# The first layer of a hybrid block batch by batch: routing in four parts, the scatter spread, keys before queries, elu summed in PSUM

### What is the reference?

```python
def softmax_kernel_feats(data, proj, is_query):        # H, DH, M = 16, 64, 64
    data_dash = einsum('bnhd,md->bnhm', data * dn, proj)
    diag = sum(square(data), -1, keepdims=True) * (dn * dn) / 2.0
    mx = max(data_dash, -1, keepdims=True) if is_query else max(data_dash)
    return ratio * (exp(data_dash - diag - mx) + EPS_KERN)
def encoder(x, ...):                                    # first layer
    q, k, v = x @ Wq, x @ Wk, x @ Wv
    qf, kf = softmax_kernel_feats(q, proj, True), softmax_kernel_feats(k, proj, False)
    kv = einsum('bnhm,bnhd->bhmd', kf, v)
    attn = einsum('bnhm,bhmd->bnhd', qf, kv) / einsum('bnhm,bhm->bnh', qf, sum(kf, 1))[..., None]
    out1 = layernorm(x + attn @ Wo, ln1_g, ln1_b)
    return layernorm(out1 + elu(out1 @ W1 + b1) @ W2 + b2, ln2_g, ln2_b)   # DFF = 512
def mixture(x):                                         # 160 experts, 128 -> 64 -> 128
    probs = sigmoid(x @ router_w.T + expert_bias)
    top_w, top_idx = top_k(probs, 8)                    # top_w normalised, times 2.5
    return sum over the 8 experts of top_w * expert(x) + shared_expert(x)
```

### Which lines change?

- Attention, feed-forward part and routing run for each of the four batches in turn. Routing of a half is done in two parts; the second resumes from saved counts, so that slots of the first part stay as they are.
- A batch's 64 scatters are spread over the next batch's stages: 3 a key tile, 2 a query tile, 3 times 4 in the feed-forward part, 4 times 3 in the routing. Only the last batch's 64 are left for the expert stage. In the second layer's softmax attention the two a diagonal step become one or two at every step.
- In attention keys and values come first; a query tile then goes through features, weighing, transposing and projecting in one loop, two tiles behind one another. The constant in the features is added by ScalarE; VectorE's sum for the denominator loses one operation.
- The feed-forward weights are loaded once, with the first gain and offset folded into them. For elu, exp (limited to 1) and relu are no longer added on GpSimd: both are multiplied by W2 and summed in PSUM, with the constant -1 folded into the bias.
- In every routing stage, of both layers, the shared expert moves from the end to beside the choice of experts.
- The inverse square root takes three steps instead of four.

```diff
 BPH = BATCH // HALVES
-SEND_WITH_QUERIES, SEND_WITH_KEYS, SEND_IN_TAIL, SEND_BEFORE_FFN, SEND_A_MASK = 2, 36, 1, 8, 2
+SEND_A_KEY_TILE, SEND_A_QUERY_TILE, SEND_IN_FFN, SEND_IN_ROUTE = 3, 2, 4, 3
+SEND_A_STEP = (1, 2, 1, 1, 2, 1, 1, 2, 1, 1, 2, 1)
...
+    for _ in range(3):
         dve.drain()
...
+            pe.wait_ge(ffn_landed, 160)
+            pe.wait_ge(folded, 2)
+            for c in range(FFC):
+                nc.tensor.matmul(psw[:, 0, c:c + 1], F.w1[:, c * P:(c + 1) * P], offset1[:], start=True, stop=True)
+            for c in range(FFC):
+                last = nc.tensor.matmul(psw[:, 1, 0:DM], G.ones[:], F.w2[:, c, :], start=(c == 0), stop=(c == FFC - 1))
+            last.then_inc(ffn_summed, 1)
             pe.wait_ge(row_ready, 1)
...
+
+            for t in range(TPB):
+                pool.wait_ge(k_squared, t + 1)
                 if send:
-                    send(SEND_WITH_KEYS)
-                weigh(b)
+                    send(SEND_A_KEY_TILE)
+            fold_squares(0)
+            fold_squares(1)
+            pool.wait_ge(ksum_ready, 1)
+            for t in range(TPB):
+                weigh(t)
+                if send:
+                    send(SEND_A_QUERY_TILE)
+                if t + 2 < TPB:
+                    fold_squares(t + 2)
...
+            pe.wait_ge(cleared, 2)
+            for t in range(TPB):
+                if t:
+                    values(t, 0)
+                key(t)
+                if t:
+                    values(t, 1)
+                key_dash(t)
+                if t:
+                    add_kv(t - 1)
+                else:
+                    values(0, 0)
+                    values(0, 1)
+            query(0)
+            query_dash(0)
+            add_kv(TPB - 1)
+            query(1)
+            spread_sums()
+            fold_output()
+            query_dash(1)
+            query(2)
+            for t in range(1, TPB + 2):
+                if t + 1 < TPB:
+                    query_dash(t + 1)
+                if t >= 3:
+                    project(t - 3)
+                if t >= 2:
+                    turn(t - 2)
+                if t + 2 < TPB:
+                    query(t + 2)
+            project(TPB - 1)
 
...
+            def query_features(t):
+                act.wait_ge(q_arg, t + 1)
+                if t >= KEPT_Q:
+                    act.wait_ge(qs_ready, t - KEPT_Q + 1)
+                nc.scalar.activation(qe[:, t % KEPT_Q, :], arg[:, t % 2, :], ACT.Exp).then_inc(q_exp, 1)
+                act.wait_ge(q_exp, t + 1)
+                nc.scalar.activation(qe[:, t % KEPT_Q, :], qe[:, t % KEPT_Q, :], ACT.Identity, bias=eps[:]).then_inc(q_ready, 1)
...
+            def normalise(t):
+                dve.wait_ge(prod_ready, t + 1)
+                nc.vector.reduce_sum(den[:], prod[:, t % 2, :].rearrange(heads, k=MF), AX.X).then_inc(prod_taken, 1)
+                nc.vector.drain()
+                nc.vector.reciprocal(inv[:], den[:])
+                nc.vector.drain()
+                if t >= 2:
+                    dve.wait_ge(qT_done, 2 * t - 2)
+                nc.vector.tensor_tensor(qs[:, t % 2, :].rearrange(heads, k=MF), qe[:, t % KEPT_Q, :].rearrange(heads, k=MF),
+                                        bc(inv[:], MF), ALU.mult).then_inc(qs_ready, 1)
+
...
+                    query_peak(t)
+                    query_argument(t)
+                normalise(t - 2)
+                if t >= 4:
+                    add_out(t - 4)
+            add_out(TPB - 2)
+            add_out(TPB - 1)
...
+            def down(u):
+                for c in range(FFC):
+                    for part, ready in ((high, up_taken), (low, low_ready)):
+                        pe.wait_ge(ready, FFC * u + c + 1)
+                        for t in range(PER):
+                            last = nc.tensor.matmul(psY[:, u, t * DM:(t + 1) * DM], part[:, u, c, t * P:(t + 1) * P], F.w2[:, c, :],
+                                                    start=(c == 0 and part is high and t == 0), stop=(c == FFC - 1 and part is low),
+                                                    skip_group_check=True)
+                last.then_inc(down_done, 1)
+
+            turn(0)
+            up(0)
+            turn(1)
+            up(1)
+            down(0)
+            down(1)
...
+            def squash(u, c):
+                act.wait_ge(up_done, FFC * u + c + 1)
+                nc.scalar.activation(low[:, u, c, :], psH[:, c, :], ACT.Exp, bias=F.b1[:, c:c + 1]).then_inc(exp_done, 1)
+                nc.scalar.activation(high[:, u, c, :], psH[:, c, :], ACT.Relu, bias=F.b1[:, c:c + 1]).then_inc(up_taken, 1)
...
+            def shared(u):
+                if u:
+                    pe.wait_ge(hs_ready, u)
+                nc.tensor.matmul(ps_hi[0:INTER, 1, :], wgs[:], xnT[:, u * HALF:(u + 1) * HALF], start=True, stop=True).then_inc(up_shared, 1)
+                pe.wait_ge(hs_ready, u + 1)
+                if u >= 2:
+                    pe.wait_ge(shared_taken, u - 1)
+                for t in range(4):
+                    last = nc.tensor.matmul(ps_hi[:, 2 + u % 2, t * DM:(t + 1) * DM], hs[:, u % HS, t * P:(t + 1) * P], wds[:],
+                                            start=True, stop=True)
+                last.then_inc(shared_done, 1)
+
...
                 nc.vector.tensor_scalar(extra[:], count, -1.0, 0.0, ALU.add, ALU.max)
                 nc.vector.drain()
-                nc.vector.tensor_copy(ends[:, 0, :], extra[:])
+                if resumed:
+                    nc.vector.tensor_tensor(more[:], extra[:], G.old_extra[:], ALU.subtract)
+                    nc.vector.drain()
...
+                if resumed:
+                    nc.vector.tensor_tensor(older[:], number_f[:], G.old_tiles[:], ALU.subtract)
+                    nc.vector.drain()
+                    nc.vector.tensor_scalar(delta[:], delta[:], G.old_tiles[:], None, ALU.add)
+                    nc.vector.tensor_scalar(ends[:, 1 - now, :], ends[:, now, :], older[:], 0.0, ALU.is_le, ALU.add, accum_out=owner[:])
+                else:
+                    nc.vector.tensor_scalar(ends[:, 1 - now, :], ends[:, now, :], number_f[:], 0.0, ALU.is_le, ALU.add, accum_out=owner[:])
                 nc.vector.drain()
                 nc.vector.tensor_scalar(delta[:], delta[:], float(P), None, ALU.mult)
-                nc.vector.tensor_scalar(owner[:], owner[:], float(EXPERTS - 1), None, ALU.min).then_inc(owner_ready, 1)
...
                 within = ps_lo[:].rearrange("p a (b e) -> p (a b) e", b=2)[:, :, 0:EXPERTS]
-                nc.vector.scalar_tensor_tensor(over, within, PICKED + P, delta[:].unsqueeze(1).to_broadcast([P, TPB, EXPERTS]),
+                early = G.old_delta if resumed else delta
+                nc.vector.scalar_tensor_tensor(over, within, PICKED + P, early[:].unsqueeze(1).to_broadcast([P, TPB, EXPERTS]),
                                                ALU.is_ge, ALU.mult)
+                if resumed:
+                    nc.vector.tensor_tensor(key, within, more[:].unsqueeze(1).to_broadcast([P, TPB, EXPERTS]), ALU.is_ge)
+                    nc.vector.drain()
+                    nc.vector.tensor_tensor(key, key, delta[:].unsqueeze(1).to_broadcast([P, TPB, EXPERTS]), ALU.mult)
+                    nc.vector.drain()
+                    nc.vector.tensor_tensor(over, over, key, ALU.add)
                 nc.vector.drain()
...
             norm()
             dve.wait_ge(made, 1)
             dve.wait_ge(router_landed, 32)
             nc.vector.tensor_copy(number_f[:], number[:])
             nc.vector.tensor_scalar(share[:], column[0:1, :], 1.0 / PER_EXPERT, None, ALU.mult).then_inc(share_ready, 1)
-            for w in range(2):
+            for w in range(WINDOWS):
                 add_bias(w)
-            for w in range(2):
+            for w in range(WINDOWS):
                 choose(w)
+                for u in (2 * w, 2 * w + 1):
+                    add_shared(u)
             plan()
-            for w in range(2):
+            for w in range(WINDOWS):
                 find_places(w)
-                if w == 0:
+                if w == 0 and last_part:
                     write_owners()
                 order_weights(w)
-            add_shared()
-
-
...
 
         @block.gpsimd
         def _(pool):
-            scatter(TPH * TOPK)
+            scatter(TPH * TOPK - scatter.sent)
             pool.wait_ge(S.scattered[1], 16 * TPH * TOPK)
...
-                    for i, e in enumerate(DIAGONAL):
-
-                        q0 = STEPS[e][2]
-                        tile = pT[:, e % KEPT, :, q0:q0 + P]
-
+                    for e in range(len(STEPS)):
                         pool.wait_ge(e_taken, ((b * GB + g) * len(STEPS) + e + 1) * HG + BANKS)
-                        nc.gpsimd.affine_select(out=tile, in_=tile, compare_op=ALU.is_ge, fill=0.0, base=0,
-                                                pattern=[[0, HG], [1, P]], channel_multiplier=-1).then_inc(masked, 1)
```

(174 more changed lines are left out.)

716 lines of the change are left out of this document (306 added, 410 removed).

### Where does the old version spend its time?

One profiled execution on the slowest core, in us unless ns is written; L12 is line 12 of the kernel. 1 busy time (PEld: TensorE's weight loads), 2 busy tenths in 40 slices (PEclk: granted clock), 3 DMA queues, 4 the chain that ended last, 5 costly groups with the idle time before them and its releaser, 6 DMA issues. The chain is left out here.

```text
span 3561.8 us, 40647 instructions
## 1 busy us (share of the span) xinstructions
PE 2151.4 (60%) x13775; PEld 1251.8 (35%) x13775; DVE 1572.7 (44%) x3823; ACT 1112.1 (31%) x2082; POOL 1280.0 (36%) x1320
## 2 busy tenths in 40 slices
PE   6879537685534049466588883598884207856600
PEld 3355423343422036344333432243322105534400
DVE  6565675362663001133667656666636101113333
ACT  0324212232220047334244351134441006633400
POOL 0121314362524720444034342024441670144375
PEclk9989767787765579777678675567875558977855
DMA  6500000000451147455412100311107416755521
GB/s 264 220 1 1 10 3 20 20 24 20 93 106 57 57 149 255 151 169 174 140 33 50 33 25 15 97 38 52 37 26 141 109 62 200 228 154 162 175 70 48
DMA packets 162245, 328.69 MB, mean 92 GB/s; under 512 B 32022, under 2 KB 44054, under 8 KB 157430
## 3 DMA queue, kind: packets, MB, share of 16 engines
q1 hardware_dynamic: 129276, 258.96, 24.6%
q0 software_dynamic: 32768, 67.17, 6.6%
HBM read 168.14 MB, written 157.48 MB: 91 GB/s over the span
## 5 line engine op out<-in xcount | busy, mean ns | idle before, releaser
L829 POOL DMA_INDIRECT g_xs<-slots_out,g_place x256 | 242.5, 947 | 525.0 <-DMA slots_out<-n_y 185.7
L804 POOL DMA_INDIRECT slots_in<-r_xs,g_place x256 | 246.5, 963 | 247.1 <-POOLq L89 164.1
L829 POOL DMA_INDIRECT r_xs<-slots_out,g_place x256 | 242.1, 946 | 142.8 <-DVE g_x L842 72.7
L804 POOL DMA_INDIRECT slots_in<-g_xs,g_place x256 | 249.5, 975 | 83.1 <-issue 67.4
L1298 DVE COPY n_staged_w<-wgd 128x192 f32 x256 | 51.4, 263 | 493.0 <-PE n_psY L1240 396.9
L1298 DVE COPY m_staged_w<-wgd 128x192 f32 x256 | 51.6, 264 | 484.4 <-PE m_psY L1240 400.8
L1739 DVE TENSOR_REDUCE B_peak<-B_psM 128x1 f32<-128x512 f32 (+3 forms) x384 | 194.1, 552 | 105.4 <-PE B_psM L1602 67.4
L1739 DVE TENSOR_REDUCE b_peak<-b_psM 128x1 f32<-128x512 f32 (+3 forms) x384 | 193.5, 552 | 96.2 <-PE b_psM L1602 66.7
L1720 ACT ACTIVATE b_pT<-b_psE 128x512 f32<-128x512 f32 (+3 forms) x384 | 162.9, 494 | 220.1 <-PE b_psE L1615 209.8
L1720 ACT ACTIVATE B_pT<-B_psE 128x512 f32<-128x512 f32 (+3 forms) x384 | 162.2, 494 | 193.0 <-PE B_psE L1615 159.5
L1229 PE MATMUL m_psH<-m_xT,wgd 128*64 128x128 f32 x640 | 63.3, 328 | 220.2 <-issue 119.8
(11 more groups left out here) (511 smaller groups left out, 5051.2 us busy)
## 6 DMA issues: line engine op xcount, KB each, us to landing
slots_in<-g_xs SPq DMA_DIRECT2D x36, 1024.0 KB
m_rows<-slots_in SPq DMA_DIRECT2D x144, 256.0 KB
slots_out<-m_y SPq DMA_DIRECT2D x144, 256.0 KB
n_rows<-slots_in SPq DMA_DIRECT2D x144, 256.0 KB
slots_out<-n_y SPq DMA_DIRECT2D x144, 256.0 KB
wgd<-in_w_downT SPq DMA_DIRECT2D x16, 1280.0 KB, 18.2
wgd<-in_w_gateT SPq DMA_DIRECT2D x8, 1280.0 KB, 20.3
b_qS<-q_parts SPq DMA_DIRECT2D x24, 192.0 KB
```

The lines of the kernel that those rows point to most:

```text
L804: self.nc.gpsimd.indirect_dma_start(self.G.slots_in[self.h], bass.IndirectOffsetOnAxis(self.G.place[:, TPH * self.h + t, k:k + 1], 0), sel ...
L829: self.nc.gpsimd.indirect_dma_start(self.rows(i)[:, k, :], None, self.G.slots_out[t // TPH], bass.IndirectOffsetOnAxis(self.G.place[:, t, ...
```

### What were the times without the change?

| | |
|---|---|
| time, median of 3 runs | 3562.73 us (3561.94 to 3579.21) |
| the profiled execution's own time | 3562.98 us |
| its span | 3561.8 us |
| busy share of PE, DVE, ACT, POOL | 60%, 44%, 31%, 36% |
| mean granted TensorE clock | 0.73 of full speed |
| POOL busy with the 128 scatters of the first layer's first half | 125.5 us |

### What happened to the run time?

Run time went down by 6.9%.

The kernel after takes 3332.68 us (median; 3306.19 to 3349.85), the kernel before beside it 3576.71 us (3561.94 to 3590.38): ratio 0.9313, 95% interval 0.9283 to 0.9343, or 244 us less. The forecast was 185 us less, 3,375 us, range 3,300 to 3,460.

A forecast was written before the change was run, and what follows sets the result against it. The serial order of a batch and stalls beside long scatter runs were taken as the bounds; 70 + 70 + 55 + 40 - 45 - 5 = 185 us less gave 3,375 us, range 3,300 to 3,460.

The forecast's parts named there:

- first layer's routing in four parts, folds, start: First layer's routing: four parts at about 55 us each, 220 instead of 174, 45 us more; the folds add 5.
- The stall beside attention: First layer's attention: long scatter runs lengthen two batches from 296 to 373 us; spreading returns 77, taken as 70.
- The stall in the expert stage: Start of first layer's expert stage, 154 us nearly all scatters: half the stall goes with half the scatters, about 70 us.
- The merged query pass: First layer's attention: one loop at 8 us a tile, 64 plus ends of 12 instead of 90; 55 us saved in all.
- The shared expert's tail: Last 22 of a routing's 87 us; the second layer's two routings save most of that, 40 us together.
- The way to slower: Stalls follow scatters' number, returning nothing of 140 us; merged loop costs 25 us a batch: about 3,672 us; slower 0.04.

### Why was the prediction right in direction and size, and what it missed?

The main cause of the 244 us is that GpSimd's indirect scatters no longer go out in long runs, and less often in pairs behind GpSimd work that others wait for. Between the two traces the three places where this was so lost 73 us (attention of the first layer), 81 us (its expert stage) and 86 us (softmax attention), 240 of the 250.6 us between the spans. In the kernel after, with 36 of a batch's 64 scatters put back into one run, the time rose by 105 us; these are three runs, 35 us each, where the kernel before had two. With pairs of scatters and gathers put back behind the eight mask steps of softmax attention it rose by 86 us. With the runs that the change had left, at the head of the two expert stages, broken up too, the time fell by a further 152 us, to 3181.05 us. In none of the three did the number of scatters change.

The sum, term by term, from the stages of the two traces (positive is time saved):

| step | predicted, us | measured, us |
|---|---|---|
| scatters beside attention in the first layer spread | 70 | 85, less 12 that the spread ones cost |
| query tiles in one pass, keys first | 55 | 30 |
| feed-forward part | 0 | 0 |
| first layer's routing in four parts, folds, start | -50 | -36 |
| first layer's expert stage, half the scatters left | 70 | 81 |
| softmax attention | 0 | 86 |
| second layer's two routings, shared expert beside the choice | 40 | 15 |
| second layer's expert stage and end | 0 | 1 |
| sum | 185 | 250 (the two profiled spans differ by 250.6) |

The sum came out nearer than its terms: two were some 25 us too large each, and softmax attention, on which nothing was forecast, gave 86. Without it the same trace would show 164 us instead of the forecast 185. Of the 86, some 19 are found only in this execution; in two others of the same code softmax attention took about 770 us instead of 751.

**The stall beside attention: right.** Forecast was that spreading returns the 77 us by which scatters lengthened two batches, taken as 70. Before, two batches of attention took 286.1 us without scatters and 370.9 with them, 85 us apart at equal compute. After, attention of a batch takes 135.5 us without scatters and 139.4 with 40 of them spread beside it: the stall is gone, and a spread scatter costs about 0.1 us (3.9 / 40).

**The stall in the expert stage: right, and larger in what was left.** Forecast was half of the stall for half of the scatters, 70 us; it was 81, which is 64 times the 1.27 us at which they are issued. In the kernel after the other 64 still go out in one run, from 1041.06 us on. GpSimd's timeline shows its end (start, duration, operation, idle time before it and what ended that):

```profile
1120.87 0.96 POOL L843 DMA_INDIRECT slots_in<-g_xs,g_place  x1 [0.30 <-issue]
```

ScalarE's timeline in the same stretch:

```profile
1072.09 0.60 ACT L1348 ACTIVATE m_xT<-m_psX 128x512 f32<-128x512 f32 x1 [6.61 <-remote]
1094.47 0.60 ACT L1360 ACTIVATE m_y<-m_psY 128x512 f32<-128x512 f32 x1 [21.79 <-remote]
1116.88 0.39 ACT L1354 ACTIVATE m_hT<-m_psH 128x256 f32<-128x256 f32 x1 [21.80 <-remote]
1127.37 0.60 ACT L1348 ACTIVATE m_xT<-m_psX 128x512 f32<-128x512 f32 x1 [10.11 <-remote]
1130.93 0.60 ACT L1360 ACTIVATE m_y<-m_psY 128x512 f32<-128x512 f32 x1 [2.96 <-remote]
1131.42 0.38 ACT L1354 ACTIVATE m_hT<-m_psH 128x256 f32<-128x256 f32 x1
```

The last scatter ends at 1121.8 us; ScalarE, which since 1057 us had stood idle for 6.61 to 21.80 us ahead of each instruction, issues them back to back from 1130.9 on. The first scatters of a run hold nothing back yet: ScalarE's instruction at 1051.04 us still came after only 1.05 us of idle time, with eight scatters issued; in the run of 36 put back beside the keys its waits began after some ten.

**Softmax attention: the term that was missing.** The sum has no term for it; it counted long runs only, and here scatters and gathers already went out in pairs. But a pair behind each mask made GpSimd the bound of the eight mask steps (with pairs put back, one mask every 3.08 us, against 1.89 behind a single one), while it had nothing to issue in the other four. Spread over all twelve steps, the same work took 406 and 345 us instead of 432 and 405. Some of the eight still have a pair; the eight masks of a group span 16.7 us instead of 21.5 in most groups of the second half. Two thirds of the gain are TensorE's busy time, which fell at equal work as the clock rose: for the same 2104 matmuls it went from 355.81 to 339.01 us in the first half and from 338.95 to 300.19 us in the second, where the mean granted clock rose from 0.74 to 0.84 of full speed and TensorE's waits for masks fell from 35.5 to 16.5 us. In two other executions of the same code the second half had 0.78 and 0.79, so not all of that rise is due to the change. The Trainium skill, page "TensorE: Matmul & The Clock Gate", section "What's actually happening", says that the throttled state is the default and that activity releases it; the trace agrees in direction with these clocks.

**The merged query pass: right, measured against a wrong base.** It was to save 14 us a batch: 58 us of keys, eight query tiles of 8 us and 12 us of ends, 134 us, instead of 148. Without scatters a batch went from 143 (286.1 / 2) to 135.5 us: 7.5 us, 30 in all. So the new length was forecast within 2 us (within 6 with scatters beside it, 139.4 us). What failed is the length before: the 148 us are half of a window from 104 to 400 us, and attention starts at 113.3. In the loop VectorE works without a break and takes 7.0 to 7.2 us a tile (its peaks of the queries start at 208.35, 215.55, 222.72 and 229.72 us); the forecast had GpSimd set the pace.

**The shared expert's tail: mis-sized.** The 22 us at the end of routing were read as time that would go away in each of the second layer's routings, 40 in all; 15 did: 11 in the first of them, and 4 in the last, counted up to its first load of rows. In the last routing VectorE finishes earlier, but the expert stage behind it starts when the loads issued beside the routing have landed. VectorE's timeline before, the last addition and the first copy of the expert stage:

```profile
2776.65 0.69 DVE L1125 TENSOR_TENSOR g_x<-g_x,n_ps_hi 128x512 f32<-128x512 f32 x1 [3.96 <-PE n_ps_hi L968]
...
2786.14 0.77 DVE L1298 COPY n_staged_w<-wgd 128x192 f32 x4 [8.80 <-DMA wgd<-in_w_downT]
```

and after, the same copy:

```profile
2542.04 0.79 DVE L1385 COPY n_staged_w<-wgd 128x192 f32 x4 [20.68 <-issue]
```

The wait before the copy grew from 8.80 to 20.68 us, and the copy comes 90 us after the routing's start before (2696.1 to 2786.1) and 91 after (2451.1 to 2542.0). After, the trace no longer names the load as what ended the wait, but TensorE's first matmul of the stage, also at 2542.04, waits for a load of rows, and the window of that routing (columns: stretch and length, PE, PEld, DVE, ACT and POOL busy, clock, DMA share, GB/s) shows the DMA engines busy all of the time:

```profile
2451.00:2542.00 91.00, 34.87 (x139) 20.06 (x139) 59.40 (x255) 9.87 (x12) 10.76 (x15) 0.54 1.00 190
```

So they were before: from 2696 to 2787 us the DMA share was 1.01, at the same 190 GB/s. This routing was shorter than the load beside it already in the kernel before, by 8.80 us, so little could be gained in it; the step of the forecast that failed is to count it like the other. Why the other gave 11 us and not 20 was not followed up.

**The way to slower: both halves fell.** The forecast's way to a slower kernel was that the stall follows the number of scatters, and that the merged pass costs 25 us a batch. At equal number the stall came and went with the run, and the merged pass saved 7.5 us a batch.

What stays open is what a long run holds back. The DMA engines are not full: in the first 90 us of the expert stage they are busy 0.22 of the time at 73 GB/s, and with the run broken up 0.83 at 264. The scatters themselves are not late; they come every 1.27 us. The Trainium skill, page "SBUF — State Buffer", section "SBUF: two separate sides", says that the engines' ports and the DMA's are disjoint, so that neither slows the other there. The trace agrees in so far as ScalarE's copies beside the run take 0.60 us, as they do elsewhere; the time passes between them. With a run of 36 put back beside the keys it passed between matmuls of one loop that wait for no signal (3.29 and 2.58 us), so signals between engines are not all of it, and in the 38 us from 358 to 396 us no packet of the DMA queues named "instruction" is counted, where the kernel after has two in as long a stretch. Both point to the supply of instructions, but few packets may also follow from few instructions executed; it was not tried.

### What carries over to other kernels?

Look in the trace for unnamed waits ("remote", "issue") on several engines at once, and ask whether GpSimd is in a run of indirect DMAs just then; if so, issue them in ones, twos or at most fours between other work; breaks of about 1.3 us between fours gave much of the time back here. Choose the places by what GpSimd owes the others: not behind an operation that TensorE waits for, if there are steps in which GpSimd has nothing to do. When a stage is forecast as unchanged, ask of it too what the change moves in it, and compare the whole of its length with the engine that ends its steps.

### What did the runs show of the hardware?

- A run of 64 indirect DMAs from GpSimd, one every 1.27 us, left ScalarE 11 instructions and TensorE 90 matmuls in 90 us. With a turned group of rows between one scatter and the next it was 120 and 800, beside 41 scatters.
- A break matters, not the pace alone: 95 scatters in 160 us, many in fours with some 1.3 us before the next four, left TensorE 949 matmuls; 128 in 171 us without a break left it 96.
- The size of the effect in attention: 36 in one run cost some 33 us a batch (99 / 3) over the same scatters spread, and 40 spread ones beside the attention of a batch about 4 us.
- A bound on GpSimd showed up as TensorE's clock: with fewer waits the same 2104 matmuls were busy 300.19, 318.55 and 320.96 us in three executions, at mean granted clocks of 0.84, 0.79 and 0.78, instead of 338.95 us at 0.74.
